# Attention scores and numerators two steps of 128 tokens at a time, layer norm's scale on two engines, and a new order of work

### What does this kernel compute?

```python
x = x + linear_attention(layernorm(x))   # x: (4, 512, 128) fp32, 16 heads of 8, causal
x = x + moe(layernorm(x))                # 8 experts, top 2, H = 512
...
# attention
q = relu(q) + 1e-6; k = relu(k) + 1e-6
kv = cumsum(einsum('bhld,bhle->bhlde', k, v), axis=2)
k_cum = cumsum(k, axis=2)
num = einsum('bhld,bhlde->bhle', q, kv)
den = maximum(einsum('bhld,bhld->bhl', q, k_cum)[..., None], 1e-6)
out = (num / den) @ out_w.T + out_b
# moe
probs = softmax(x @ router_w.T); topk_vals, topk_idx = top_k(probs, 2)
out = sum over e of w_e * (gelu(x @ w1[e].T) @ w2[e].T)
```

### What was edited?

Scores are made for two steps of 128 tokens at once: the masks and the products of both steps fill whole PSUM banks (512 columns each in four banks), one ScalarE eviction of 128x2048 takes both, and the numerators of both steps follow it; the parts of the numerator that come from the states are issued for both steps ahead of the wait for the eviction. Of layer norm's four Pool operations only the power stays on Pool; the addition of epsilon and the negated shift (now one operation) are VectorE's. The lists of work of TensorE, VectorE, ScalarE and Pool are put in another order, and the PSUM banks X_B and Y_B are given out anew. The functions `load`, `pad`, `weigh`, `send`, `sort` and `route` are as before.

```diff
-            def layernorm_scale(n, k, s_mv, s_rs):
-
-                pool.wait_ge(s_mv, TB * (k + 1))
-                pool.tensor_scalar(veps[:, n], mv[:, n, :, 1], LN_EPS, None, ALU.add).then_inc(s_rs, 1)
-                pool.wait_ge(s_rs, LN_STEPS * k + 1)
-                pool.tensor_tensor(rstd[:, n], veps[:, n], power[:], ALU.pow).then_inc(s_rs, 1)
-                pool.wait_ge(s_rs, LN_STEPS * k + 2)
-                pool.tensor_tensor(shift[:, n], mv[:, n, :, 0], rstd[:, n], ALU.mult).then_inc(s_rs, 1)
-                pool.wait_ge(s_rs, LN_STEPS * k + 3)
-                pool.tensor_scalar(shift[:, n], shift[:, n], -1.0, None, ALU.mult).then_inc(s_rs, 1)
-
             def front_scale(b):
+                pool.wait_ge(s_ve1, b + 1)
                 if b > 0:
                     pool.wait_ge(s_xn1, TB * b)
-                layernorm_scale(0, b, s_mv1, s_rs1)
+                pool.tensor_tensor(rstd[:, 0], veps[:, 0], power[:], ALU.pow).then_inc(s_rs1, 1)
 
             def back_scale(b):
+                pool.wait_ge(s_ve2, b + 1)
                 if b > 0:
                     pool.wait_ge(s_xn2, TB * b)
-                layernorm_scale(1, b, s_mv2, s_rs2)
+                pool.tensor_tensor(rstd[:, 1], veps[:, 1], power[:], ALU.pow).then_inc(s_rs2, 1)
...
             front_scale(0)
+            front_scale(1)
             residual_bias(0)
-            front_scale(1)
             front_scale(2)
+            residual_bias(1)
             product(0)
-            residual_bias(1)
+            front_scale(3)
+            residual_bias(2)
             product(1)
-            front_scale(3)
             back_scale(0)
             product(2)
             back_scale(1)
-            residual_bias(2)
+            sort(0, 0, 8)
             product(3)
-            sort(0, 0, 8)
-            sort(1, 0, 2)
+            sort(1, 0, 6)
             back_scale(2)
-            sort(1, 2, 8)
+            sort(1, 6, 8)
             residual_bias(3)
-            sort(2, 0, 2)
             back_scale(3)
-            sort(2, 2, 4)
             send(0, 0, 0)
-            sort(2, 4, 8)
+            sort(2, 0, 8)
+            sort(3, 0, 2)
             send(1, 1, 0)
-            sort(3, 0, 2)
-            for j in range(2, 4):
+            sort(3, 2, 3)
+            for j in range(2, 5):
                 send(j, j % RING, j // RING)
-            sort(3, 2, 8)
-            for j in range(4, 18):
+            sort(3, 3, 5)
+            send(5, 5, 0)
+            sort(3, 5, 8)
+            for j in range(6, 18):
...
-            def score_out(b, t):
-                n = TB * b + t
+            def score_out(b, pair):
+                n = PAIRS * b + pair
                 act.wait_ge(s_scp, n + 1)
                 if n >= 2:
                     act.wait_ge(s_num, n - 1)
-                act.activation(scores[:, n % 2].rearrange("p g m i -> p g (m i)"), ps[:, 0:G, 0:M * C],
-                               ACT.Relu).then_inc(s_sc, 1)
+                act.activation(scores[:, n % 2].rearrange("p g t m i -> p g (t m i)"), ps[:, 0:G], ACT.Relu).then_inc(s_sc, 1)
...
-            def score(b, t):
-
-
-                n = TB * b + t
+            def score(b, pair):
+
+
+                n = PAIRS * b + pair
                 pe.wait_ge(s_sc, n)
-                if t == 0:
+                if pair == 0:
                     pe.wait_ge(s_keps, b + 1)
                     pe.wait_ge(s_qx, M * (b + 1))
                     pe.wait_ge(s_set_dve, SET_MASK)
                 for g in (0, 2, 1, 3):
                     r = g // 2
-                    pe.matmul(ps[:, g, 0:M * C].rearrange("p (m i) -> p m i", m=M),
-                              fold[C * r:C * r + C].rearrange("p a i -> p (a i)"),
-                              future[C * r:C * r + C].unsqueeze(1).to_broadcast([C, M, C]), start=True, stop=False,
+                    pe.matmul(ps[:, g].rearrange("p (m i) -> p m i", i=C), fold[C * r:C * r + C].rearrange("p a i -> p (a i)"),
+                              future[C * r:C * r + C].unsqueeze(1).to_broadcast([C, 2 * M, C]), start=True, stop=False,
                               skip_group_check=True)
-                for half in range(2):
-                    at = P * t + C * half
-                    for g in range(G):
-                        mm = pe.matmul(ps[C * half:C * half + C, g, 0:M * C].rearrange("p (m i) -> p m i", m=M),
-                                       kT[GW * g:GW * g + GW, b % 2, at:at + C],
-                                       q_exp[GW * g:GW * g + GW, b % 2, :, at:at + C], start=False, stop=True,
-                                       skip_group_check=True)
+                for t in range(2):
+                    for half in range(2):
+                        at = P * (2 * pair + t) + C * half
+                        for g in range(G):
+                            mm = pe.matmul(ps[C * half:C * half + C, g, M * C * t:M * C * (t + 1)].rearrange(
+                                "p (m i) -> p m i", m=M), kT[GW * g:GW * g + GW, b % 2, at:at + C],
+                                q_exp[GW * g:GW * g + GW, b % 2, :, at:at + C], start=False, stop=True, skip_group_check=True)
                 mm.then_inc(s_scp, 1)
 
-            def numerator(b, t):
-
-                n = TB * b + t
-                if t == 0:
+            def numerator(b, pair):
+
+
+                n = PAIRS * b + pair
+                if pair == 0:
                     pe.wait_ge(s_state, 2 * (b + 1))
                     pe.wait_ge(s_v, b + 1)
                     pe.wait_ge(s_q, b + 1)
                     if b > 0:
                         pe.wait_ge(s_att, 2 * b)
-                for half in range(2):
-                    c = 2 * t + half
-                    if c > 0:
+                tiles = (2 * pair, 2 * pair + 1)
+                for t in tiles:
+                    for half in range(2):
+                        c = 2 * t + half
+                        if c > 0:
+                            for g in range(G):
+                                pe.matmul(ps[GW * g:GW * g + GW, NUM_B + half, C * t:C * t + C],
+                                          states[:, b % 2, slot(c), GW * g:GW * g + GW], qT[:, b % 2, C * c:C * c + C],
+                                          start=(c == 1 or c == 2), stop=False, skip_group_check=True)
+                pe.wait_ge(s_sc, n + 1)
+                for t in tiles:
+                    for m in range(M):
                         for g in range(G):
-                            pe.matmul(ps[GW * g:GW * g + GW, NUM_B + half, C * t:C * t + C],
-                                      states[:, b % 2, slot(c), GW * g:GW * g + GW], qT[:, b % 2, C * c:C * c + C],
-                                      start=True, stop=False, skip_group_check=True)
-                pe.wait_ge(s_sc, n + 1)
-                for m in range(M):
-                    for g in range(G):
-                        for half in range(2):
-                            mm = pe.matmul(ps[GW * g:GW * g + GW, NUM_B + half, C * t:C * t + C],
-                                           v_block(b, half, m, t, g), scores[C * half:C * half + C, n % 2, g, m],
-                                           start=(m == 0 and 2 * t + half == 0), stop=(m == M - 1), skip_group_check=True)
+                            for half in range(2):
+                                mm = pe.matmul(ps[GW * g:GW * g + GW, NUM_B + half, C * t:C * t + C],
+                                               v_block(b, half, m, t, g), scores[C * half:C * half + C, n % 2, g, t % 2, m],
+                                               start=False, stop=(m == M - 1), skip_group_check=True)
                 mm.then_inc(s_num, 1)
...
+            back_rank(0)
+            score(2, 0)
+            pe.wait_ge(s_q, 4)
+            pe.wait_ge(s_rt, ROUTE * 0 + 14)
+            replicate_rden(2)
+            pe.wait_ge(s_rdr, 3)
+            back_transpose(1)
+            pe.wait_ge(s_rdr, 3)
+            chunk_states(2)
+            back_logits(1)
+            score(2, 1)
             numerator(2, 0)
-            pe.wait_ge(s_k, 4)
-            pe.wait_ge(s_x2, 2)
-            replicate_rden(2)
-            score(2, 1)
-            pe.wait_ge(s_rdr, 3)
-            front_q(3)
-            pe.wait_ge(s_rdr, 3)
-            back_rank(0)
-            numerator(2, 1)
-            score(2, 2)
-            pe.wait_ge(s_rt, ROUTE * 0 + 14)
-            back_transpose(1)
-            pe.wait_ge(s_q, 4)
-            front_v(3)
-            back_logits(1)
-            score(2, 3)
-            pe.wait_ge(s_v, 4)
-            den_sum(3)
-            numerator(2, 2)
-            numerator(2, 3)
             pe.wait_ge(s_lg, 2)
             count_rows(0)
             back_rank(1)
+            numerator(2, 1)
+            pe.wait_ge(s_rt, ROUTE * 1 + 14)
+            pe.wait_ge(s_tab, TAB_AT[0] + 1)
+            front_v(3)
+            pe.wait_ge(s_state, 5)
+            keys_by_token(3)
             score(3, 0)
```

(264 more changed lines are left out.)

83 lines of the change are left out of this document (29 added, 54 removed).

### What did one profiled run look like?

The page is one execution under the profiler, slowest core; times in us unless marked ns, Lnnn a source line. Parts: engine busy times, 40 slices in busy tenths (PEclk is TensorE's granted clock), DMA queues, the critical chain, the costliest instruction groups (busy, mean ns, idle before and its releaser), DMA issues.

```text
span 195.9 us, 7759 instructions
## 1 busy us (share of the span) xinstructions
PE 162.3 (83%) x2779; PEld 132.2 (67%) x2780; DVE 115.1 (59%) x399; ACT 80.7 (41%) x158; POOL 100.3 (51%) x122
## 2 busy tenths in 40 slices
PE   7879899998999994897999992941999999999500
PEld 2445466575667753586899991930999999999500
DVE  5768582872999886487777692710234444443822
ACT  2176634657586244326776341110233434444100
POOL 5724450080086777737775777771134545455610
PEclk9999999999999999589999999695589999999965
DMA  5989100000000120114122231332202222229563
GB/s 181 245 331 412 52 3 3 3 3 7 5 3 19 58 59 31 57 31 92 48 83 62 79 99 54 97 114 61 61 27 83 63 76 60 60 57 247 153 164 104
DMA packets 18815, 16.88 MB, mean 86 GB/s; under 512 B 2637, under 2 KB 17359, under 8 KB 18528
## 3 DMA queue, kind: packets, MB, share of 16 engines
q1 hardware_dynamic: 16512, 12.22, 21.4%
q0 software_dynamic: 2272, 4.24, 6.7%
HBM read 10.63 MB, written 6.27 MB: 86 GB/s over the span
## 4 chain that ended last, share of the span: by engine, by line
PE 58%; issue 11%; POOL 9%; DVE 7%; DMA 6%; SPq 3%; ACT 3%; POOLq 0%; DVEq 0%; ACTq 0%
PE ps L850 15%; PE ps L835 14%; POOL sorted_rows L410 6%; PE ps L748 4%; PE ps L861 4%; PE ps L722 3%; DMA results<-ys,dest 3%; PE ps L667 2%; PE ps L661 2%; ACT rows L531 2%; PE ps L826 2%; PE ps L788 2%; DMA q_exp<-results 2%; POOL rstd L370 2%; PE ps L715 2%
## 5 line engine op out<-in xcount | busy, mean ns | idle before, releaser
L423 POOL DMA_INDIRECT results<-ys,dest x39 | 39.0, 1000 | 34.3 <-DVE ys L1293 26.4
L850 PE MATMUL ps<-w,hid 128*128 x312 | 44.5, 289 | 4.7 <-DVE ys L1293 3.7
L850 PEld LDWEIGHTS ps<-w,hid 128*128 128x128 f32 x312 | 40.3, 202 | 6.4 <-issue 6.1
L835 PE MATMUL ps<-xsT,w1e 128*128 128x128 f32 x312 | 43.3, 285 | 0.1
L410 POOL DMA_INDIRECT sorted_rows<-rows,slots x32 | 31.9, 997 | 16.1 <-issue 7.9
L835 PEld LDWEIGHTS ps<-xsT,w1e 128*128 128x128 f32 x312 | 39.9, 201 | 0.2 <-ACT xsT L555 0.2
L555 ACT COPY xsT<-ps 128x128 f32<-128x128 f32 x39 | 10.3, 265 | 53.6 <-PE ps L826 53.6
L1293 DVE TENSOR_SCALAR ys<-ps,xs 128x128 f32<-128x128 f32 x39 | 13.6, 348 | 25.6 <-PE ps L850 25.3
L1284 DVE COPY w1e<-w 128x512 f32 x39 | 17.0, 435 | 18.8 <-issue 10.0
L561 ACT ACTIVATE hid<-ps 128x512 f32<-128x512 f32 x39 | 23.4, 600 | 2.0 <-PE ps L835 1.0
L517 ACT ACTIVATE scores<-ps 128x1024 f32<-128x1024 f32 x16 | 16.4, 1024 | 11.5 <-PE ps L722 11.5
(11 more groups left out here) (135 smaller groups left out, 227.9 us busy)
## 6 DMA issues: line engine op xcount, KB each, us to landing
xs<-sorted_rows SPq DMA_DIRECT2D x39, 65.0 KB, 1.9
w<-w1T SPq DMA_DIRECT2D x1, 2048.0 KB, 10.5
w<-w2T SPq DMA_DIRECT2D x1, 2048.0 KB, 16.0
q_exp<-results SPq DMA_DIRECT2D x8, 256.0 KB, 4.6
x_tok<-x SPq DMA_DIRECT2D x4, 256.0 KB, 3.2
out<-x SPq DMA_DIRECT2D x4, 256.0 KB, 2.3
results<-ys,dest POOLq DMA_INDIRECT x39
sorted_rows<-padding SPq DMA_DIRECT2D x8, 65.0 KB, 1.7
```

The source lines that it names most:

```text
L423: pool.indirect_dma_start(out=results[:, :], out_offset=bass.IndirectOffsetOnAxis(ap=dest[t][:, 0:1], axis=0), in_=ys[t][:], in_offset=Non ...
L835: mm = pe.matmul(ps[:, HID_B + t % 2, P * c:P * c + P], w1e[t % W1S][:, P * c:P * c + P], xsT[t % 2][:], start=True, stop=True)
L850: mm = pe.matmul(ps[:, RES_BS[t % 2], 0:D], hid[t % 2][:, P * c:P * c + P], w2[:, bass.ds(w + D * c, D)], start=(c == 0), stop=(c == HC - 1))
```

### How long did it take before?

| what | value |
| --- | --- |
| time before, median of 3 runs | 196.18 us (195.85 to 198.1) |
| the profiled execution's own time | 197.74 us |
| its span in the trace | 195.9 us |
| busy: PE (TensorE) | 162.3 us, 83% |
| busy: PEld (TensorE weight loads) | 132.2 us, 67% |
| busy: DVE (VectorE) | 115.1 us, 59% |
| busy: POOL (GpSimd) | 100.3 us, 51% |
| busy: ACT (ScalarE) | 80.7 us, 41% |
| mean granted TensorE clock | 0.926 of full speed |
| PE busy in 120 to 140 us | 10.96 of 20 us, granted clock 0.73 |

### Faster or slower?

New time over old: 1.048, so slower.

The changed kernel takes 206.26 us (204.61 to 207.12, 4 runs) against 196.01 us before (now the median of 4 runs): a ratio of 1.048, 95% interval 1.040 to 1.057. It is slower. The profiled execution took 205.45 us, its span is 203.6 us (195.9 before).

What follows compares the result with a forecast made beforehand. The last 22 tiles, waiting on a chain Pool opens, bound the end; an earlier send 4 gives minus 6 us, a shorter TensorE stall perhaps 1 to 2 more, the rest small: 188.5 us, 183 to 196 in 8 of 10 cases.

Steps and rivals of the forecast that it cites:

- matmul columns stay as they are: TensorE's matmuls: column count unchanged by the change, listed among the small terms, with no time added or saved.
- The sum: The whole forecast: minus 6 us from the chain Pool opens, perhaps 1 to 2 more from TensorE, giving 188.5 us.
- the 6 us that Pool's new order was to gain: Last part: send 4 goes earlier, so load 16 leaves 6 us sooner; stores, load 17 and last part move with it.
- perhaps 2 us later: Batch 2's route, before Pool's first scatter at 89.02: about 2 us later because the ranks come after tile 0.
- The chain: End of kernel: Pool's send 4 frees tile 10's buffer, then load 16, eight padding stores, load 17, last 22 tiles.
- The new place of tile 4's result scatter: Pool's list: send 4 behind only three scatters of batch 3 and all of batch 2; tile 10 then weighted near 115.
- the 110.5 of the sum: Pool's send 4: goes at about 110.5 us instead of 118.96, landing at 113.
- 15 operations of Pool (19.2 us): Pool's queue from batch 2's first scatter: 15 more operations, 19.2 us, stand ahead of send 4.
- six scatters of batch 3: Pool's list in the kernel before: six scatters of batch 3 stand ahead of send 4, which goes out at 118.96.
- an estimate of 1.9 us: ScalarE's score eviction: 1.9 us for 2048 columns against 1024 ns for 1024, saving about 1 us in eight.
- The case against: Longer pairs and VectorE queueing for Pool's power: batches 2 and 3 8 us or more later, about 200 us; slower 0.13.

### Why was the prediction wrong?

The prediction said 188.5 us, faster with a chance of 0.70; the kernel took 206.26 us against 196.01, slower by 4.8%.

**The main cause.** TensorE ran out of instructions. Ahead of the first expert tile it stood idle for 11.7 us with nothing to wait for but its next instructions, against 2.0 us before. Every long stall ends 1.3 to 1.5 us after a packet of 16,384 bytes lands on the instruction queue, and from one to the next TensorE begins 256 instructions (128 products and 128 weight loads, where the stalls lie closest) or a whole multiple of that. When the numerators' products were made half as many and twice as wide, so that as many columns streamed in 1,024 fewer instructions, the changed kernel took 192.88 us, 13.4 us less, its stalls in the numerators' products fell from 8.7 to 1.1 us, and tile 0 as well as tile 17 came 11.9 us earlier. That run is a test of the time and no cure as it stands, since it multiplies the scores of both steps with the values of the first. The kernel before, given the like halving, went only from 196.20 to 194.22 us, though TensorE's busy time in these products fell there by about as much (3.4 us, against 3.9). So pairs, order and the split of the scale, taken together, cost nothing in the end as long as instructions arrive (a ratio of 0.977 against 0.990); with the full number of instructions they make a loss of 4.8%.

**The step that failed: "matmul columns stay as they are".** The sum priced TensorE's part of the change by its columns and took it as unchanged. By columns it was even better: TensorE's busy time ahead of the first tile fell, from 67.4 us (14 to 88 us, 2,032 products) to 63.2 us (14 to 92 us, 1,973 products, since some had moved behind that tile). But the short products of a pair's numerator (14.3 us busy for 1,024 of them, 14 ns each) went out in stretches of over 300, and these the instruction queue could not feed. A term of some 10 us, 11.7 us of stalls less the 2.0 us of before, was missing from the sum, and it is larger than the 6 us that Pool's new order was to gain.

**The second step that failed: batch 2's route "perhaps 2 us later".** The sum let Pool's scatters of batch 2 start 2 us later, because TensorE now works out the ranks of batch 2 (which its slots need) after tile 0. The first of these scatters went at 100.6 us instead of 89.0, 11.6 us later. With the numerators' products halved in both kernels it went at 89.55 us in the changed one and at 83.36 in the kernel before. So about 6 us of the delay come with the new order, where the sum had 2, and the rest, an estimate of 5.4 us by difference, with the stalls. In the changed kernel the scatter follows the start of tile 0 on TensorE by 8.7 us (91.86 to 100.60), in the kernel before by 1.1 us (87.97 to 89.02).

**What was right.** The chain was the right one: the last 22 tiles start when tile 10 is weighted, the load of tile 16 has left, and the eight padding stores have gone. Tile 10 was weighted at 126.8 instead of 121.4 us, and the end followed: tile 17 6.7 us later, the span 7.7 us longer. The new place of tile 4's result scatter did take the wait away that held tile 10 before. But Pool's list began so late that this scatter still went at 118.8 us, not at the 110.5 of the sum, and tile 10 was weighted only when VectorE's list came to it: the table of the last part kept VectorE until 124.9 us, against 117.4 before. The sum also counted 15 operations of Pool (19.2 us) from batch 2's first scatter to this one; the list has 14, and they took 18.2 us (100.60 to 118.79), so Pool's pace was right and its start was not. It read six scatters of batch 3 ahead of this one in the kernel before, where eight stand ahead, six of them directly; that changes nothing in the sum. With the stalls out of the way the change does gain, but little: 192.88 us against 194.22 with the halving in both kernels, ratios of 0.977 (0.971 to 0.984) and 0.990 (0.984 to 0.995), or about 1.3%, where 3.9% was forecast. The eviction of 2048 columns took 1879 ns, against an estimate of 1.9 us.

**The case against** was that longer pairs, and VectorE queueing for Pool's power, delay batches 2 and 3. It had the right place (batch 2's scatters near 99 us) and over a third of the loss (about 200 us in all), but not the mechanism. VectorE waited 0.8 us for Pool's power. Putting the scale back on Pool did win some 3 us (203.35 us), but in the profiled runs the last part began at the same time (tile 17 at 142.55 us against 142.83), so it isn't this wait. Where those 3 us arise stays open; the profiled executions show only a longer time at a low granted clock in the last part's first tiles.

**What else stays open.** Whether the pairs or the new lists bring the stalls is only half told apart. Running the numerators in pairs in the old order brought one short stall (198.16 us, ratio 1.002, 0.4 us of issue time). Issuing scores between the pairs of the changed kernel halved the issue time (5.7 us), but waits for other engines grew by about as much, and the time stayed at 206.8 us. An order that has neither was not tried.

### What carries over to other kernels?

Price TensorE by instructions as well as by columns: a stretch of products that take 14 ns each needs 256 instructions in under 2 us, and here, where TensorE ran out, the next 256 were there 3.5 to 4.0 us after the last (from the end of one stall to the end of the next). An idle time that the profile puts down to "issue", in the middle of a long run of short matmuls, is to be set beside the packets of the instruction queue. If it ends a fixed time after each, and the stalls lie a multiple of 256 instructions apart, what to try is fewer and wider instructions. Longer work in between cut the stalls here too (11.7 to 5.7 us), but brought waits of its own and no time; a placing that brings none was not found. Putting small pieces of work together helps where it lowers the number of instructions; where it only lines up as many of them more closely, it can lose.

### What did the runs show of the hardware?

TensorE's instructions came in packets of 16,384 bytes, one for each 256 instructions. That the queue is TensorE's is read from its count: 21 packets in the changed kernel and in the kernel before, 17 in both when 1,024 instructions (4 x 256) were left out. In all six profiled kernels that show stalls over 0.25 us put down to issue ahead of the first tile (26 stalls; the kernel before with halved products shows none), the count of the instructions that TensorE had begun before the stall leaves the same remainder, 193, when it is divided by 256.

In the changed kernel, between 20 and 92 us, each packet took 0.9 to 1.5 us, and TensorE went on 1.3 to 1.5 us after the end of the packet that it waited for. Where two stalls follow each other directly, the packet for the second began 1.1 to 1.3 us after the end of the first, so the next block was not on its way any earlier; from end to end the pairs lie 3.5 to 4.0 us apart. The closest two successive packets started 3.40 us apart there, and 3.31 us in any of the seven profiled kernels. The kernel before was not far from that pace either: 16 of its packets came between 19.0 and 85.8 us, one each 4.4 us.

The Trainium skill's page "Runtime: NRT & Kernel Launch", section "Instruction fetch mechanics", says that an engine's instructions are refilled in blocks of 16 KiB, 256 instructions, by the sequencer's own DMA queue while the current block runs. The sizes agree with the 16,384 bytes and the 128 + 128 instructions here. It also says that the cost of crossing a block is mostly hidden; here it was not, with 11.7 us of stalls in 78 us.
